# First MLP of an audio tower: down products with features on the partitions for blocks 0 to 13

### What is the reference?

```python
gu = jnp.einsum('bsd,hd->bsh', x, wq_gu)        # x: layer norm of the hidden rows; wq_*: ternary weights
gate, up = jnp.split(gu, 2, axis=-1)            # 2048 hidden units each
h = jax.nn.silu(gate) * up
hn = rms_norm(h)                                # over the 2048 units of a token
return jnp.einsum('bsh,dh->bsd', hn, wq_p)      # the down product, 512 features out
...
h = h + _L0_ffn_ref(_layernorm(h, axis=-1), L0_ffn_w_gate_up, L0_ffn_w_proj)
```

### What does the change do?

For blocks 0 to 13 the down product takes the weights as the stationary side (128 units x 128 features) and the 448 tokens as the moving columns; the sums stand with features on the partitions, one bank for each 128 features. While block 15 is made, ScalarE copies the four sums to `heads_sum`, and TensorE turns them back into the banks by token (`sums_over`, 4 turns for each tile) before it adds blocks 14 and 15 by token as before. The order in `last_blocks` is new, and the three products of `keep_warm` behind it are gone.

```diff
@@ ScalarE, mlp0
                     if not at(j, NB0 - 1):
                         gate_up_slot(j + 1, 1 - s)
+                    else:
+                        for o in range(KD):
+                            if o < KD - 1:
+                                act.wait_ge(sums_done, o + 1)
+                            else:
+                                act.wait_ge(m["proj_done"], NB0 - 2)
+                            nc.scalar.activation(heads_sum[:, o, :], acc[o][:, 0:NT],
+                                                 ACT.Copy).then_inc(sums_taken, 1)
@@ TensorE
+            def sums_over(t):
+
                 for o in range(KD):
                     turn(acc[t][0:TT, o * P:(o + 1) * P], heads_sum[:, o, tok(t)], o == 0, P)
@@ down0_tile
-                    last = mm(acc[t][0:TT, :], h[:, tok(t)], tring[s][:, 1024:1536], start=(first(j) and i == 0),
+                    last = mm(acc[t][0:TT, :], h[:, tok(t)], tring[s][:, 1024:1536], start=False,
@@ down0
-                for t in range(TILES):
-                    last = down0_tile(j, s, t)
+                for o in range(KD):
+                    for i, h in enumerate((hhi[s], hlo[s])):
+                        last = mm(acc[o][:, 0:NT], tring[s][:, 1024 + o * P:1024 + (o + 1) * P], h[:],
+                                  start=(first(j) and i == 0), stop=(at(j, NB0 - 3) and i == 1))
+                    if at(j, NB0 - 3) and o < KD - 1:
+                        last.then_inc(sums_done, 1)
                 last.then_inc(M[0]["proj_done"], 1)
@@ last_blocks
+                pe.wait_ge(m["sq_ready"], NB0 - 1)
+
+                for b in range(2):
+                    mm(bank[b][0:TT, 0:TILES], zeros[:, 0:TT], zeros[:, 0:TILES], start=True, stop=False)
+                square_sums(0, ssq, last=False)
+                pe.wait_ge(sums_taken, KD)
+                sums_over(0)
                 pe.wait_ge(m["wp_ready"], j)
                 pe.wait_ge(m["lo_ready"], j)
                 down0_tile(j - 1, 1 - s, 0)
-                pe.wait_ge(m["sq_ready"], NB0 - 1)
-
-                for b in range(2):
-                    mm(bank[b][0:TT, 0:TILES], zeros[:, 0:TT], zeros[:, 0:TILES], start=True, stop=False)
-                square_sums(0, ssq, last=False)
                 pe.wait_ge(sq0_ready, 1)
                 square_sums(0, hsq, last=True).then_inc(ss_done, 1)
                 for t in range(1, TILES):
                     square_sums(t, ssq, last=False)
+                sums_over(1)
                 pe.wait_ge(m["wp_ready"], NB0)
                 pe.wait_ge(m["lo_ready"], NB0)
                 down0_tile(j, s, 0)
@@
-                for t in range(1, TILES):
+                down0_tile(j - 1, 1 - s, 1)
+                pe.wait_ge(m["lo_ready"], NB0 + 1)
+                down0_tile(j, s, 1)
+                for t in range(2, TILES):
+                    sums_over(t)
+                for t in range(2, TILES):
                     down0_tile(j - 1, 1 - s, t)
-                pe.wait_ge(m["lo_ready"], NB0 + 1)
-                for t in range(1, TILES):
+                for t in range(2, TILES):
                     down0_tile(j, s, t)
@@
             last_blocks()
-            keep_warm(bs, 3)
```

More of the change, by code:

```diff
@@ L284, in audio_tower @@
                                                  "sq_ready")})
+        sums_done, sums_taken = sem("sums_done"), sem("sums_taken")
         sq0_ready, hidden_kept = sem("sq0_ready"), sem("hidden_kept")
@@ L1685, in last_blocks @@
                 m, j, s = M[0], NB0 - 1, (NB0 - 1) % 2
-                pe.wait_ge(m["wp_ready"], j)
-                pe.wait_ge(m["lo_ready"], j)
-                down0_tile(j - 1, 1 - s, 0)
                 pe.wait_ge(m["sq_ready"], NB0 - 1)
@@ L1693, in last_blocks @@
                 square_sums(0, ssq, last=False)
+                pe.wait_ge(sums_taken, KD)
+                sums_over(0)
+                pe.wait_ge(m["wp_ready"], j)
+                pe.wait_ge(m["lo_ready"], j)
+                down0_tile(j - 1, 1 - s, 0)
                 pe.wait_ge(sq0_ready, 1)
```

### What did one profiled run look like?

One profiled execution on the slowest core, in us unless ns is written; L12 is line 12 of the kernel. 1 busy time (PEld: TensorE's weight loads), 2 busy tenths in 40 slices (PEclk: granted clock), 3 DMA queues, 4 the chain that ended last, 5 costly groups with the idle time before them and its releaser, 6 DMA issues. The chain is left out here.

```text
span 597.5 us, 13410 instructions
## 1 busy us (share of the span) xinstructions
PE 577.2 (97%) x4940; PEld 404.4 (68%) x4940; DVE 462.8 (77%) x849; ACT 273.2 (46%) x494; POOL 213.8 (36%) x178
## 2 busy tenths in 40 slices
PE   8999999999999999999999998999999999989996
PEld 4447777666777666678888887555555555558884
DVE  4886998998999999577655565787768778789985
ACT  2156445445544445464444323433333333577773
POOL 3230445554445554427644431000000000027995
PEclk9999999999999999999999999999999999999999
DMA  8941677556666665000320004355454545000001
GB/s 241 344 150 28 230 281 277 211 210 241 257 250 249 208 212 183 21 0 1 95 57 0 1 1 124 103 142 139 137 157 125 139 135 135 20 1 1 1 2 61
DMA packets 28434, 77.24 MB, mean 129 GB/s; under 512 B 7297, under 2 KB 9345, under 8 KB 28401
## 3 DMA queue, kind: packets, MB, share of 16 engines
q1 hardware_dynamic: 28400, 76.81, 39.8%
HBM read 75.77 MB, written 1.02 MB: 129 GB/s over the span
## 5 line engine op out<-in xcount | busy, mean ns | idle before, releaser
L527 POOL TENSOR_TENSOR rstd<-mv,half 112x1 f32<-112x1 f32 x32 | 19.3, 604 | 216.7 <-DVE mv L935 206.2
L1449 PE MATMUL bank<-xT,wring 128*128 128x384 f32 (+1 forms) x304 | 94.1, 444 | 1.0 <-ACT xT L682 0.6
L547 POOL TENSOR_TENSOR regB<-regB 128x1536 bf16<-128x1536 bf16 (+1 forms) x18 | 49.9, 2773 | 112.3 <-DVE regB L1056 112.3
L1449 PEld LDWEIGHTS bank<-xT,wring 128*128 128x128 f32 x304 | 52.4, 190 | 33.8 <-issue 10.0
L1465 PEld LDWEIGHTS bank<-wring,xT 128*128 128x128 f32 x512 | 59.8, 192 | 5.2 <-issue 1.0
L1465 PE MATMUL bank<-wring,xT 128*128 128x128 f32 x512 | 60.6, 275 | 0.7 <-DVE smT L1026 0.4
L548 POOL TENSOR_TENSOR regA<-regB 128x1536 bf16 (+2 forms) x18 | 50.8, 2822 | 2.8 <-POOL regB L547 2.2
L1415 PE MATMUL acc<-zT,woring 128*128 128x448 f32 x128 | 51.5, 545 | 0.0
L760 ACT ACTIVATE sm<-sm 128x28 f32<-128x28 f32 x32 | 7.2, 226 | 90.0 <-DVE sm L1014 90.0
L1415 PE MATMUL acc<-hT,woring 128*128 128x448 f32 x112 | 45.1, 546 | 0.0
L1643 PE MATMUL bank<-xTlo,tring 128*128 128x448 f32 x120 | 43.9, 366 | 0.0
(11 more groups left out here) (207 smaller groups left out, 1234.6 us busy)
## 6 DMA issues: line engine op xcount, KB each, us to landing
wring<-wqkv SPq DMA_DIRECT2D x16, 768.0 KB, 6.2
regB<-wf SPq DMA_DIRECT2D x16, 768.0 KB, 7.6
wg<-wg SPq DMA_DIRECT2D x16, 768.0 KB, 8.9
regB<-words SPq DMA_DIRECT2D x128, 66.0 KB, 2.2
woring<-wo SPq DMA_DIRECT2D x32, 256.0 KB, 3.1
wring<-wq SPq DMA_DIRECT2D x16, 384.0 KB, 3.6
krT<-scales SPq DMA_DIRECT2D x16, 192.0 KB, 3.4
regB<-scales SPq DMA_DIRECT2D x16, 192.0 KB, 3.4
```

Of the source, the lines that this page charges most:

```text
L527: nc.gpsimd.tensor_tensor(rstd[:, t:t + 1], mv[:, t, 1:2], half[:, 0:1], ALU.pow).then_inc(rstd_ready, 1)
L547: link(nc.gpsimd.tensor_tensor(qr[:, cc], absw[s][:, cc], qd[:, cc], ALU.add))
L1449: return mm(packed(bq, tiles), w[:, k * P:(k + 1) * P], later((spread, dense)[n](xT[:, k, :], tiles)), start=(k == 0), stop=(k == KD - 1))
```

### How fast was the old version?

| | |
|---|---|
| time, median of 3 | 599.47 us (598.31 to 600.21) |
| the profiled execution: its time | 599.21 us |
| the profiled execution: its span | 597.5 us |
| TensorE (PE) busy | 577.2 us, 97% of the span |
| VectorE (DVE) busy | 462.8 us, 77% |
| ScalarE (ACT) busy | 273.2 us, 46% |
| GpSimd (POOL) busy | 213.8 us, 36% |
| stretch 301.0 to 336.6 us (blocks in steady state) | PE busy 35.60 of 35.60 us, granted clock 1.00 |
| stretch 341.5 to 349.0 us (end of the first MLP) | PE busy 6.55 of 7.50 us |
| stretch 349.0 to 356.0 us | PE busy 7.00 of 7.00 us |
| ScalarE idle ahead of the Silu of block 15 | 2.18 us, ended by a product of TensorE |

### What was predicted before the run?

TensorE was taken to bound the stretch, its matmuls without a gap. From 599.47 us, 3.36 us off for down products and 0.4 us added for turns gave 596.5 us, 8 times in 10 between 595.5 and 598.2.

### Did it help?

The kernel needs nearly the same time, 0.42% less.

The changed kernel took 596.35 us, the median of 13 runs (595.17 to 598.69), against 599.24 us for the kernel before beside it (13 runs, 597.84 to 600.38). The ratio is 0.9958 with a 95% interval of 0.9948 to 0.9969: faster by 0.4%.

The account below looks back on a forecast made before the run.

Parts of the forecast that it names:

- Blocks: Down products of 14 blocks on TensorE: eight per block at the gate products' pace, 0.03 us less each, 3.36 us off.
- Turns: Sixteen added turns of the sums on TensorE, at 0.43 us for four: 1.72 us added.
- What absorbs them: End of the MLP on TensorE: 1.12 us and about 0.2 us take up turn time; 0.4 us remain.
- The fillers and the wait behind them: TensorE after the last down product: three fillers, then waiting for the normalized first tile, 1.12 us for turns to use.
- a wait for squares: A wait on TensorE at the end of the MLP, of which the turns use up about 0.2 us.
- ScalarE's copies: Four copies of the sums ahead of the last Silu, in about 2.18 us of ScalarE idle time; no delay on TensorE.
- VectorE's chain: First tile's update at the end: sums come near 342.7 us, GpSimd's root releases it at 343.22, so the chain holds.
- The sum: Whole kernel: 599.47 - 3.36 + 0.4 = 596.5 us.
- The other side: Sums reach VectorE after the root and another wait keeps the blocks' pace: about 601 us; chance of slower 0.06.

Follow-up runs that it names:

- first profiled execution: Profiled run of the changed kernel beside the kernel before; it took 598.69 us, the slowest of its 13 runs, with a span of 597.0 us.
- the first series: The changed kernel against the kernel before, 13 runs each: median 596.35 us against 599.24 us, ratio 0.9958.
- the second: The changed kernel again, no edit, beside the other experiments and the kernel before: 595.29 us against 598.58 us, ratio 0.9948.

### Why was the prediction right?

**The main cause.** TensorE is the bound in the blocks of the first MLP, and a down product takes it less time with fewer columns moving. Eight products of each block moved 512 features; now they move 448 tokens. In an execution of the changed kernel at full clock the block took 4.865 us instead of 5.10 us, 3.30 us over 14 blocks. The two tests that settle it: the kernel before with nothing but 448 columns in 13 of the blocks (64 of the 512 features are left out of them) took 595.35 us against 598.58 us, with blocks of 4.85 us; the changed kernel with 512 columns again, and the copies, the turns and the new order at the end still there, took 599.16 us, with blocks of 5.08 us.

The Trainium skill says in "TensorE: Matmul & The Clock Gate", section "Wait — 56ns, not 53.3ns?", that back-to-back products at full clock start the columns divided by 2.4 GHz plus about 2.5 ns apart. An estimate from that page is 215.8 ns at 512 columns and 189.2 ns at 448, so 26.7 ns for 64 columns. The trace shows 30 ns (232.5 less 202.5 ns), near that difference. Each distance by itself is longer in the trace than the page's, by 16.7 ns at 512 columns and 13.3 ns at 448, and the trace decides.

**Blocks.** It was forecast that eight down products with 448 columns keep the pace of the gate products, 0.03 us less each, 3.36 us in all. Measured: 3.30 us. The loads of 128 columns of weights, which replaced loads of 112, did not slow the products: eight took 1.62 us, and 1.61 us with loads of 112 and the same 448 columns.

**Turns.** Sixteen turns were put at 1.72 us, from four turns at the end of the first attention. Measured: 1.56 us.

**What absorbs them.** The fillers and the wait behind them, 1.12 us, and about 0.2 us of a wait for squares were to take up most of the turns, 0.4 us to remain. Measured: 0.34 us. The rows of the two ends, from start to start, show that three terms were off. The turns took 0.16 us less than forecast. The sums of squares, with their waits and the two small products that clear their banks, took 1.50 us instead of 1.81 us, 0.31 us less and not 0.2 us. But the 16 down products of blocks 14 and 15 took 4.05 us instead of 3.84 us; these 0.21 us the forecast put at nothing. The first product behind a group of turns stands 0.31 us ahead of the next (336.44 to 336.75 us), where two of them in a row stand 0.23 us apart, and the new order has two more such places than the old. That the three errors nearly cancel is luck.

**ScalarE's copies.** They were to delay nothing on TensorE. In the first profiled execution the four took 1.82 us, and ScalarE then still waited 0.28 us for TensorE; in the one at full clock it was 1.83 us and 0.21 us.

**VectorE's chain.** VectorE updates the first tile of hidden rows when both its sums and the reciprocal root from GpSimd are there; the root was to stay the later one, and it did. The update was released by the root, after the same 0.79 us, and started as long after the last gate products as before: 3.37 us (339.85 to 343.22 us before, 335.78 to 339.15 us in the changed kernel at full clock).

**The sum.** Forecast: 2.96 us less. From the gate products of block 1 to the turn of the first normalized tile the execution at full clock took 78.46 us (264.43 to 342.89 us) instead of 81.42 us (265.20 to 346.62 us), 2.96 us less; behind that turn both executions need the same, 250.9 us before and 250.8 us after, to the end of the span. That the two numbers agree to the last digit is luck as well: the blocks gave 0.06 us less than forecast, and the end cost 0.06 us less. The spans of these two executions differ by 3.8 us; another 0.77 us lies ahead of block 1 (265.20 against 264.43 us), where the kernel before with 448 columns, whose program is the same up to there, stood at 263.81 us. The medians differ by 2.89 us in the first series and by 3.29 us in the second.

**What the prediction did not have.** Its sum supposes one pace and one clock. One profiled execution of the changed kernel lost 1.61 us to a clock at half its level in the first products of the MLP, and ran all its blocks at 4.96 us, which is another 1.40 us from block 1 to the end of block 15's gate products (72.75 instead of 71.35 us). Read alone, that trace would have given a gain of 1.6 us instead of 3.0 us between the same two points, and a wrong account of it.

The other side, a time near 601 us, had two conditions: sums that reach VectorE after the root, and another wait in the blocks that keeps them at their pace. Neither was met.

### What carries over to other kernels?

Where TensorE is busy without a gap, look at which side of a product moves: moving the side with fewer columns can pay. With 448 against 512 it paid 30 ns for each of 112 products, with as many products as before (4 tiles of 112 tokens, 4 groups of 128 features), and the sums could be turned back for less (16 turns, 1.56 us, most of it in time that fillers and a wait had taken). A filler is free only while the engine would wait anyway; once the wait was gone, three of them put back moved the next turn by 0.64 us in the trace. And when a trace contradicts the timing, compare stretches that the change does not touch, such as the gate products here, and profile the kernel a second time before explaining the difference.

### What did the hardware show that was not expected?

The same product ran at two paces at the same granted clock. Products with 448 columns and 128 x 128 weights stood 0.2025 to 0.203 us apart in most stretches of the first MLP; in the execution whose clock had fallen at its start they stood 0.2067 us apart in every block, long after the clock was back at 1.00. The fall is not needed for it: in the kernel with 512 columns put back, the first sixteen gate products took 3.31 us (0.207 us each) without a fall, and 3.24 us from the next block on.

Nor is the change needed. In the MLP of the second layer, which the change does not touch, the kernel before shows both paces at a granted clock of 1.00: 22 distances from 540.49 to 545.04 us make 0.2068 us each, the 36 from 545.70 us on 0.2025 us (timeline of TensorE, first products of the two rows):

```profile
540.49 0.37 PE L1770 MATMUL bank<-xTlo,gu_w 128*128 128x448 f32 x1
...
545.70 0.37 PE L1770 MATMUL bank<-xTlo,gu_w 128*128 128x448 f32 x1
```

The pace can also change with no other product between: in the kernel with 512 columns put back, in one unbroken row of such products in that second MLP, 21 distances from 575.88 to 580.14 us make 0.203 us each and 21 from 580.35 to 584.68 us 0.206 us. No run took it apart, so the cause stays open. It is worth 1.4 us in the blocks of the first MLP.

The fall of the clock at the start of the MLP was in one of the six profiled executions (of the kernel before, the changed kernel twice, and the three others), after the same norm in which TensorE idles in all of them. What decides it was not tried.
